# Token-major feed-forward for the last two batches, freely bound PSUM banks, packed gates, another load order

### What is the reference?

```python
def act_quant(x):
    scale = 127.0 / jnp.clip(jnp.max(jnp.abs(x), axis=-1, keepdims=True), 1e-05)
    return jnp.clip(jnp.round(x * scale), -128, 127) / scale
def weight_quant(w):
    scale = 1.0 / jnp.clip(jnp.mean(jnp.abs(w)), 1e-05)
    return jnp.clip(jnp.round(w * scale), -1, 1) / scale
...
h = bit_linear(x, w1)                                  # 128 -> 512, x and w1 quantised
h = depthwise_conv1d(h.transpose(0, 2, 1), conv_w, conv_b)   # 3 taps along the 64 tokens
h = _silu(h.transpose(0, 2, 1))
return bit_linear(h, w2)                               # quantised per token again, 512 -> 128
...
x = _layernorm(x + state_space(x))
x = _layernorm(x + cross_attention(x, ctx, mask))
x = _layernorm(x + feed_forward(x))
```

### Which lines change?

- The 8 fixed banks become 7 whose uses are listed freely in `bank_uses`, in the order of TensorE's calls; the eighth (`pIdle`) takes the filler products.
- Batches 2 and 3 do the feed-forward token-major, one tile of 128 tokens at a time. The convolution is folded into the first product: three copies of `w1`, each scaled by one tap, split in high and low halves (`taps_hi`, `taps_lo`), against the tokens shifted by -1, 0 and +1 (`shifts`). A tile is then one bank of 128 tokens x 512 hidden channels, and the largest value is one reduction along the free axis. The copies lie in buffers that head pairs and projections no longer need. Batch 3 also goes through memory and attention one tile at a time (`C3a`, `C3b`), and the last two batches are stored by tile.
- The two gate halves are projected into one bank and each later step takes 512 columns at once.
- All of x and the gate weights are loaded ahead of the head weights, x of batches 1 to 3 in one transfer.
- The calls of every engine stand in a new order, with 14 `keep_warm` calls in place of 70.

```diff
+class Chain:
+    def __init__(self, name, n, tiles, sem, steps):
+        self.n, self.tiles, self.i, self.name = n, tiles, n % 2, name
+        self.cols = slice(128 * tiles[0], 128 * tiles[-1] + 128)
+        self.key = (n,) if len(tiles) == NT else (n, tiles[0])
+        self.sem = {eng: sem(f"{name}_{eng}") for eng in steps}
+        self.at = {step: (self.sem[eng], k + 1) for eng, names in steps.items() for k, step in enumerate(names)}
...
+        shifts = sb("shifts", [128, 3, 128])
+        taps_raw = P[0][:, 0:6, :].rearrange("p a b -> p (a b)").rearrange("p (k f) -> p k f", k=3)
+        taps_hi, taps_lo = (G[:, 0:12, :].rearrange("p a b -> p (a b)").rearrange("p (k f) -> p k f", k=3) for G in (G_hi, G_lo))
+        near_hi, near_lo = ([G[:, 12:15, :].rearrange("p a b -> p (a b)"), vg[:, 0:3, :].rearrange("p a b -> p (a b)")]
+                            for G, vg in ((G_hi, wvg_hi), (G_lo, wvg_lo)))
+        bias_row = P[0][0:1, 12:14, :].rearrange("p a b -> p (a b)")
...
-            "DEC": [("G", 0)] + [("UNIT", n, s) for n in batches for s in range(S)] + [(use, N - 1) for use in ("XQ",) + late_d],
+            "DEC": [("VAL0", 0), ("H2", 0), ("PAIR", 3, 4), ("PAIR", 3, 7), ("M", 3, 0), ("DEC", 3, 1), ("H0", 1),
+                 ("OUT", 3, 0), ("VV", 3, 0), ("ACC", 3, 0)],
...
-            load_x(0)
+            load_x(mine(0), first_loaded)
             load(early_s[:, :], early, early_loaded)
+            load(wvg[:, :, :], w_vg, vg_loaded)
+            load_x(slice(NT, TILES), rest_loaded)
             load_heads(0)
-            load(wvg[:, :, :], w_vg, vg_loaded)
-            load_x(1)
-            load_x(2)
-            load_x(3)
...
+            store_tile(F2a)
+            store_tile(F2b)
+            store_tile(F3a)
+            store_tile(F3b)
...
+            def fold_low(k):
+                pool.wait_ge(taps_high, k + 1)
+                pool.tensor_tensor(taps_lo[:, k, :], taps_raw[:, k, :], taps_hi[:, k, :].bitcast(F32), ALU.subtract).then_inc(taps_low, 1)
...
+            def gate_tanh(n):
+                bank = bank_of["GATE", n]
+                bank.wait(act, ("GATE", n))
                 if n >= 2:
                     act.wait_ge(Yg_ready.sem, Yg_ready.at(n - 2))
-                act.activation(gT[n % 2][:, j, :], bank.t[:, 0:W], ACT.Tanh, scale=0.5).then_inc(g_tanh.sem, 1)
+                act.activation(flat(gT[n % 2][:, :, :]), bank.t[:, :], ACT.Tanh, scale=0.5).then_inc(g_tanh.sem, 1)
...
+            def fold_high(k):
+                bank = bank_of["TAPS", k]
+                act.wait_ge(bank.read, bank.number["TAPS", k])
+                for use in (("PAIR", 3, HH - 2), ("PAIR", 3, HH - 1)):
+                    bank_of[use].wait(act, use)
+                act.activation(taps_hi[:, k, :], taps_raw[:, k, :], ACT.Copy).then_inc(taps_high, 1)
...
+            def tile_high(f):
+                bank, t = bank_of["XQ", *f.key], f.tiles[0]
+                bank.wait(act, ("XQ", *f.key))
+                if f.n == 2:
+                    for use in (("PAIR", 3, HH - 2), ("PAIR", 3, HH - 1), ("GATE", 3)):
+                        bank_of[use].wait(act, use)
+                else:
+                    before = bank_of["H", f.n - 1, t]
+                    before.wait(act, ("H", f.n - 1, t))
+                f.then(act.activation(near_tokens(f, 0), bank.t[:, 0:384], ACT.Copy), "xq_hi")
+            def tile_tanh(f):
+                bank, t = bank_of["H", *f.key], f.tiles[0]
+                bank.wait(act, ("H", *f.key))
+                f.then(act.activation(hidden(f), bank.t[:, :], ACT.Tanh, scale=0.5), "tanh")
+            def tile_silu(f):
+                bank = bank_of["H", *f.key]
+                bank.wait(act, ("H", *f.key))
+                bank.done(act.activation(hidden(f), bank.t[:, :], ACT.Silu))
+            def tile_integers(f):
+                bank, t = bank_of["QT", *f.key], f.tiles[0]
+                bank.wait(act, ("QT", *f.key))
+                down = DOWN_BEFORE[f]
+                down_bank = bank_of["DOWN", *down]
+                down_bank.wait(act, ("DOWN", *down))
+                bank.done(act.activation(qi[:, :, col(t)], bank.t[:, :].rearrange("p (c l) -> p c l", c=FB), ACT.Copy, bias=-MAGIC))
...
+            def fold_taps(k):
+                bank = bank_of["TAPS", k]
+                bank.wait(dve, ("TAPS", k))
+                dve.wait_ge(bank_of["M", 2, S - 1].filled, bank_of["M", 2, S - 1].fill_number["M", 2, S - 1])
+                bank.done(dve.tensor_tensor(taps_raw[:, k, :], bank.t[:, :], w1[:, :].bitcast(F32), ALU.mult))
+            def tile_low(f):
+                bank, t = bank_of["XQ", *f.key], f.tiles[0]
+                f.wait(dve, "xq_hi")
+                bank.done(dve.tensor_tensor(near_tokens(f, 1), bank.t[:, 0:384], near_tokens(f, 0).bitcast(F32), ALU.subtract))
+            def tile_silu(f):
+                bank = bank_of["H", *f.key]
+                f.wait(dve, "tanh")
+                bank.done(dve.scalar_tensor_tensor(hidden(f), hidden(f), 1.0, bank.t[:, :], ALU.add, ALU.mult))
+            def tile_largest(f):
+                bank, t = bank_of["H", *f.key], f.tiles[0]
+                dve.wait_ge(bank.read, bank.number["H", *f.key])
+                f.then(dve.tensor_reduce(um[f.i][:, t:t + 1], hidden(f), AX.X, ALU.max, apply_absolute_value=True), "um")
+            def tile_step(f):
+                t = f.tiles[0]
+                f.wait(dve, "um")
+                f.then(dve.tensor_scalar(ud[f.i][:, t:t + 1], um[f.i][:, t:t + 1], 2e-5 if f.n == 2 else 1e-5, 1.0 / 127.0, ALU.max, ALU.mult), "ud")
...
+            def tile_round(f):
+                t = f.tiles[0]
+                f.wait(dve, "us")
+                f.then(dve.tensor_scalar(hidden(f), hidden(f), us[f.i][:, t:t + 1], MAGIC, ALU.mult, ALU.add), "rounded")
+            def tile_sum(f):
+                bank, t = bank_of["DOWN", *f.key], f.tiles[0]
+                f.wait(dve, "uscale")
+                bank.wait(dve, ("DOWN", *f.key))
+                dve.wait_ge(x3_ready[f.n - 2], 1) if f.n - 2 < 2 else None
+                bank.done(dve.scalar_tensor_tensor(r3[f.i][:, t, :], bank.t[:, 0:128], um[f.i][:, t:t + 1], x2[f.i][:, t, :],
+                                                   ALU.mult, ALU.add))
...
+            def near_transposed(f):
+                bank = bank_of["XQ", *f.key]
+                quantised[f].wait(pe, "xq")
+                pe.wait_ge(pads_set, 4)
+                bank.turn(pe, ("XQ", *f.key))
+                bank.fill(pe.matmul(bank.t[:, 0:384], xq[f.i][:, f.tiles[0], :], flat(shifts[:, :, :]), start=True, stop=True))
+            def taps_spread(k):
+                bank = bank_of["TAPS", k]
+                pe.wait_ge(w1_ready, 1)
+                bank.turn(pe, ("TAPS", k))
+                for c in range(FB):
+                    src = fcw[:, c, k:k + 1] if k < 3 else fcb[:, c:c + 1]
+                    last = pe.transpose(bank.t[:, col(c)], src.broadcast_to([128, 128]), id_f)
+                bank.fill(last)
+            def tile_up(f):
+                bank, xbank, t = bank_of["H", *f.key], bank_of["XQ", *f.key], f.tiles[0]
+                taps_bank = bank_of["TAPS", 3]
+                pe.wait_ge(taps_bank.read, taps_bank.number["TAPS", 3])
+                bank.turn(pe, ("H", *f.key))
+                pe.matmul(bank.t[:, :], ones[0:1, :], bias_row, start=True, stop=False)
+                pe.wait_ge(taps_low, 3)
+                pe.wait_ge(xbank.read, xbank.number["XQ", *f.key])
+                for k in range(3):
+                    hi, lo = (near_tokens(f, low)[:, col(k)] for low in range(2))
+                    w_hi, w_lo = taps_hi[:, k, :], taps_lo[:, k, :]
+                    pe.matmul(bank.t[:, :], hi, w_hi, start=False, stop=False)
+                    pe.matmul(bank.t[:, :], hi, w_lo, start=False, stop=False)
+                    last = pe.matmul(bank.t[:, :], lo, w_hi, start=False, stop=(k == 2))
+                bank.fill(last)
+            def tile_rounded_transposed(f):
+                bank = bank_of["QT", *f.key]
+                f.wait(pe, "rounded")
+                bank.turn(pe, ("QT", *f.key))
+                for c in range(FB):
+                    last = pe.transpose(bank.t[:, col(c)], hidden(f)[:, col(c)], id_f)
+                bank.fill(last)
...
-            quantised_transposed(3)
...
-            ffn_up(3, 1)
-            ffn_up(3, 0)
-            ffn_up(3, 2)
-            ffn_up(3, 3)
...
+            attention_scores(C3a)
...
+            near_transposed(F2a)
+            near_transposed(F2b)
+            ffn_down(1)
+            tile_up(F2a)
+            tile_up(F2b)
+            near_transposed(F3a)
+            tile_rounded_transposed(F2a)
+            near_transposed(F3b)
+            tile_up(F3a)
+            tile_up(F3b)
+            tile_down(F2a)
+            tile_rounded_transposed(F3a)
```

(90 more changed lines are left out.)

1550 lines of the change are left out of this document (753 added, 797 removed), and 15 rows, old and new, of the table bank_uses.

### What did one profiled run look like?

The page is one execution under the profiler, slowest core; times in us unless marked ns, Lnnn a source line. Parts: engine busy times, 40 slices in busy tenths (PEclk is TensorE's granted clock), DMA queues, the critical chain, the costliest instruction groups (busy, mean ns, idle before and its releaser), DMA issues.

```text
span 159.5 us, 3625 instructions; the slowest of 8 cores (155.4 to 159.5 us)
## 1 busy us (share of the span) xinstructions
PE 137.3 (86%) x1306; PEld 97.4 (61%) x1306; DVE 103.9 (65%) x342; ACT 97.3 (61%) x251; POOL 60.8 (38%) x104
## 2 busy tenths in 40 slices
PE   7537899999999999999999999999877778688740
PEld 2236799976856897877879676656653445253310
DVE  0102606338316626269946999998859999999991
ACT  4206627599565674767798898426694425688402
POOL 2324900093500355722266223622624434608222
PEclk9965568799999999999999999999999999999995
DMA  4989980000000000000000000000000000000001
GB/s 107 216 162 276 347 345 4 0 6 0 4 0 4 2 0 4 0 0 6 0 4 0 0 6 0 4 2 0 4 0 0 4 0 2 0 0 2 33 33 66
DMA packets 2565, 6.55 MB, mean 41 GB/s; under 512 B 290, under 2 KB 1442, under 8 KB 2420
## 3 DMA queue, kind: packets, MB, share of 16 engines
q1 hardware_dynamic: 2548, 6.33, 13.9%
HBM read 5.81 MB, written 0.52 MB: 40 GB/s over the span
## 4 chain that ended last, share of the span: by engine, by line
PE 51%; DVE 28%; issue 5%; ACT 5%; DMA 5%; POOL 2%; SPq 1%; POOLq 0%; DVEq 0%; ACTq 0%
PE pM L1673 7%; PE pP L1557 5%; DMA P<-in_wb 5%; PE pP L1558 5%; PE pP L1559 5%; DVE fa L1167 3%; DVE u L1215 3%; PE pDEC L1663 3%; DVE qi L1231 2%; DVE st_c L1069 2%; PE pA L1686 2%; PE pDEC L1661 2%; DVE hm L1189 2%; DVE ML L1038 1%; PE pY L1699 1%
## 5 line engine op out<-in xcount | busy, mean ns | idle before, releaser
L1539 PE MATMUL pC<-warm_src 128*128 128x512 bf16 x82 | 22.3, 416 | 1.7 <-DVE warm_src L939 0.9
L624 ACT ACTIVATE P<-pP 128x512 f32<-128x512 f32 x32 | 18.6, 598 | 8.3 <-PE pP L1559 8.0
L1557 PE MATMUL pP<-xn_hi,G_hi 128*128 128x256 f32 x64 | 20.7, 323 | 0.4 <-ACT P L624 0.4
L1558 PE MATMUL pP<-xn_lo,G_hi 128*128 128x256 f32 x64 | 18.7, 292 | 0.0
L1559 PE MATMUL pP<-xn_hi,G_lo 128*128 128x256 f32 x64 | 18.5, 290 | 0.0
L1673 PE MATMUL pM<-P,xnT 128*64 128x512 f32 x64 | 17.2, 612 | 0.2
L633 ACT ACTIVATE Lm<-pDEC 128x512 f32<-128x512 f32 x16 | 9.6, 599 | 8.9 <-PE pDEC L1663 8.8
L1539 PEld LDWEIGHTS pC<-warm_src 128*128 128x128 bf16 x82 | 8.3, 105 | 10.6 <-issue 2.8
L1038 DVE TENSOR_TENSOR ML<-pM,Lm 128x512 f32<-128x512 f32 x16 | 10.9, 680 | 5.6 <-PE pM L1673 5.6
L1557 PEld LDWEIGHTS pP<-xn_hi,G_hi 128*128 128x128 f32 x64 | 13.1, 204 | 2.3 <-issue 2.2
L1558 PEld LDWEIGHTS pP<-xn_lo,G_hi 128*128 128x128 f32 x64 | 13.1, 204 | 0.0
(11 more groups left out here) (282 smaller groups left out, 373.3 us busy)
## 6 DMA issues: line engine op xcount, KB each, us to landing
later_s<-in_later SPq DMA_DIRECT2D x1, 1417.5 KB, 13.7
P<-in_wc SPq DMA_DIRECT2D x2, 512.0 KB, 8.1
P<-in_wb SPq DMA_DIRECT2D x2, 512.0 KB, 9.8
bf_s<-in_bf SPq DMA_DIRECT2D x1, 544.0 KB, 12.4
x_s<-in_x SPq DMA_DIRECT2D x4, 128.0 KB, 9.3
ctxT<-in_ctx_t SPq DMA_DIRECT2D x1, 512.0 KB, 13.9
out_x<-x_s SPq DMA_DIRECT2D x4, 128.0 KB, 1.8
wvg<-in_w_vg SPq DMA_DIRECT2D x1, 256.0 KB, 8.9
```

Of the source, the lines that this page charges most:

```text
L624: last = act.activation(P[n % 2][:, 2 * k:2 * k + 2, :], bank.t[:, :].rearrange("p (h l) -> p h l", h=2), ACT.Copy)
L1539: pe.matmul(bank.t[:, :], warm_src[:, 0:1].broadcast_to([128, 128]), warm_src[:, 0:1].broadcast_to([128, 512]), start=True, stop=True)
L1557: pe.matmul(dst, w_hi, x_hi, start=True, stop=False)
L1558: pe.matmul(dst, w_hi, x_lo, start=False, stop=False)
```

### What were the times without the change?

| | before |
|---|---|
| median of 3 runs | 160.93 us (160.66 to 161.15) |
| the profiled execution | 161.26 us |
| its span, slowest core (core 1) | 159.5 us |
| spans of all 8 cores | 155.4 to 159.5 us |
| TensorE busy | 137.3 us (86%) |
| VectorE busy | 103.9 us (65%) |
| ScalarE busy | 97.3 us (61%) |
| GpSimd busy | 60.8 us (38%) |

### What was expected?

The prediction took VectorE to bound the kernel from 119 us on; its saving of 6.4 us, with the start within 1 us either way and the middle hardly moving, gave 160.9 - 6.4 = 154.5 us, range 149.5 to 160 us.

### What happened to the run time?

The kernel now needs 3.9% more time.

The changed kernel takes 166.94 us (166.37 to 168.52) against 160.80 us for the kernel before, a ratio of 1.039 (95% interval 1.030 to 1.048): 6.1 us slower. The profiled execution took 166.57 us, with a span of 164.6 us on its slowest core.

The account below looks back on a forecast made before the run.

Parts of the forecast that it names:

- From 119 us on VectorE bounds the kernel: From 119 us to the end: VectorE is busy 20.31 of 20.60 us, then 16.21 of 17.70 us.
- VectorE saves about 6.4 us in its bound stretch: Feed-forward of batches 2 and 3: token-major work in place of channel-major saves VectorE about 6.4 us.
- the 17.8 us counted: VectorE's channel-major feed-forward work before the change: 8.9 us a batch, 17.8 us for batches 2 and 3.
- 1.6 us for the whole tile: VectorE's estimated token-major work on one tile, part of 7.8 us for four tiles.
- some 2.2 to 2.6 us: TensorE's time for a token-major tile of nine 512-column products; about 10 us in all against 2 us.
- the filler that goes leaves room for that: TensorE from 119 us on: dropping filler makes room for the tile products, about 10 us in all.
- From the last tile's tokens to the end: Tail of the kernel, transfer through store: 16 to 17 us, against 19.9 us before.
- Filler as room: From 119 us on, 17.1 us of TensorE's activity is filler, whose removal leaves room for real products.
- between 1 us lost and 1 us won: Kernel start: head weights arrive 2 to 3 us later but projections fill the wait; net -1 to +1 us.
- hardly moves: The stretch up to 105 us, full of TensorE work, hardly changes.
- The strongest way to the other side: Later head weights shift the TensorE-bound middle 3 us and tile products queue: 163 us; slower had chance 0.10.

### Why was the prediction wrong?

It forecast 154.5 us, 6.4 us faster, and 166.94 us were measured, 6.1 us slower than before. **The main cause is that the change put a queue of real products into the end of the kernel and at the same time took away the filler that held TensorE's clock.** With 18 filler products put back between 120 and 133 us the kernel took 162.73 us, so 4.2 of the 6.1 us are the clock. The other 1.9 us are a gain that did not come and a later start: at full clock the new tail was hardly shorter than the old one (21.3 against 22.2 us from the third batch's quantised tokens to the last product), and it begins 3.6 us later. In the median core that makes 2.8 us; the slowest core of the kernel before was itself late. Point by point:

**"From 119 us on VectorE bounds the kernel": right for the kernel before, and the ground on which the sum failed.** That an engine is full says what a microsecond taken from it is worth only until the next engine is full. After the change VectorE has 2.51 of 6 us of work from 138 to 144 us and TensorE 6.00, and VectorE stands idle for 3.42 us there, on the slowest core, until the first tile has come through TensorE at half clock and then ScalarE. With the clock held up it is different again: VectorE has 5.91 of 6 us from 132 to 138 us and still bounds the stretch up to the last tile's tokens. Two of three products of every tap left out changed that stretch from 9.6 to 9.5 us, no more.

**"VectorE saves about 6.4 us in its bound stretch": the term that was mis-sized.** Its busy time went from 103.9 to 103.0 us, 0.9 us. With the filler put back, the way from the third batch's tokens to the last tile's tokens took 9.6 us in place of 8.0 us, so the stretch that VectorE bounds grew. The traces show three reasons, without a split of the 5.5 us among them. First, the means of single instructions (0.41 and 0.47 us) were added up as if they came one behind the other, but successive ones overlap. Before the change:

```profile
150.77 1.07 DVE L1215 TENSOR_TENSOR u<-u,pDEC 128x256 f32<-128x256 f32 x3
```

Three take 1.07 us, 0.36 us each, so the channel-major work was worth less than the 17.8 us counted. Second, a tile has three small steps (scale, its inverse, the output scale) of 0.15 to 0.2 us besides its reductions, twice as many as before because there are two tiles. Its split, largest value and rounding alone (0.56, 0.69 and 0.48 us) come to 1.7 us, where the forecast had 1.6 us for the whole tile, so these steps were hardly counted. Third, VectorE waits inside instructions for GpSimd, which splits the folded taps in three subtractions of 1.27 us: beside one of them two rescalings of the third batch's tokens took 1.47 us in place of 0.47 us, beside another two operations of the norm took 1.74 us in place of 0.60 us.

**A tile takes TensorE "some 2.2 to 2.6 us", and "the filler that goes leaves room for that": right for the nine products, wrong for the tile and for the room.** The nine products of a tile take 2.3 us at full clock. But the tile takes 3.3 us, because the bias product, one row against 512 columns, costs 1.05 us and was left out of the list, and the shifting product costs 0.65 us more: with both the four tiles come to some 16 us and not 10. Without the bias products, and with the filler, the kernel took 160.55 us, 2.2 us less, at par with the kernel before. So the queue is on the path, but only at the very end: 1.6 of 4.2 us came through, nearly all of it behind the last tile's tokens, and VectorE's steps stand close behind it.

**From the last tile's tokens to the end, forecast as 16 to 17 us: near.** It was 17.5 us on every core, with or without filler, against 19.9 us before, and 16.0 us without the bias products. What spoiled the sum lies ahead of these tokens. They were ready 7.7 us later than before in the median core (144.2 against 136.5 us), and 5.3 us later with the filler put back.

**Filler as room: the assumption behind these steps, and the one that failed first.** The prediction counted 17 us of filler as TensorE's spare time. It was also what kept the clock up. In the changed kernel TensorE has 4.05 of 6 us of work from 126 to 132 us, the granted clock falls to 0.50, the lower of its two levels (1.2 and 2.4 GHz), and the first tile then takes 5.9 in place of 3.3 us. VectorE's fixed order has a step of this tile ahead of the next tokens, so they wait: the way from the third batch's tokens to the last tile's took up to 13.8 us, in place of 9.6 us with the filler back. The Trainium skill, "TensorE: Matmul & The Clock Gate", section "What's actually happening", says that the throttled state is the default and activity releases it, and by that rule a tail with its filler taken out is a tail at half clock wherever the real work is thin; the trace agrees here, and the prediction had no term for it. The loss goes by the work that meets the low clock: in the kernel before, with 61 filler products out and the clock at 0.50 from 132 us to the end, the way from the third batch's tokens to the last product took 23.6 in place of 22.2 us, 1.4 us longer, as TensorE's work there is thin.

**At the start "between 1 us lost and 1 us won", and a middle that "hardly moves": wrong.** In the median core the first product from the head weights starts at 16.1 in place of 10.4 us, and the last head values come 3.6 us later than before. In between TensorE is nearly full in both kernels, so it makes up only 2.1 us. The changed kernel on core 4 at the start:

```profile
6.40 5.81 PE L1733 MATMUL pIdle<-warm_src 128*128 128x512 bf16 x14
14.76 0.41 PE L1746 MATMUL pM<-early_s,xs 128*128 128x128 f32 x2 [2.55 <-DVE xs L1072]
...
16.43 1.92 PE L1765 MATMUL pM<-P 128*128 128x128 f32 x8
```

TensorE stands behind the transpose of the last batch of x. The loads alone are not it: the kernel before with only the load order changed started its head products at 13.1 us, so the weights do come 2.7 us later as forecast, but it had the tokens only 1.2 us later and took 161.07 us, not clearly more than before. Nor can they be taken back alone: the changed kernel with filler and the old order of loads took 168.14 us, 5.4 us more, as its calls want x first. What remains, some 2.4 us, goes with the new order of calls at the start, which was not taken apart: it is argued from the waits, not shown.

**The strongest way to the other side was named, and its price was near.** "The later head weights shift the TensorE-bound middle by 3 us and the nine-product tiles queue one behind the other, eating the gain at the end, 163 us": with the clock held up, the kernel took 162.73 us. It had too small a chance, and the clock came on top. That the price fits is in part luck: the later weights alone shift the third batch's tokens by 1.2 us and not by 3 us, the rest of the 3.6 us goes with the new calls.

The folding of the taps was the last piece: cut to 16 of 512 columns, with filler, the kernel took 161.12 us, 1.6 us less than with filler alone, as it lies in the stretch in which VectorE is full; the third batch's tokens came 1.3 us earlier. Without bias products and with the folding cut, the two gains together gave 159.45 us, 0.6% below the kernel before. What bounds that last state was not taken further.

### What carries over to other kernels?

Before filler products are dropped because real work comes, look at the stretch just ahead of that work: if the filler held the clock there, the real work can start at half clock, as here, and now it is on the path. Price an exchange between engines on both sides, with the whole instruction list of the new form (bias product, shifts, scale steps), by the time from one start to the next and not by the mean length of one. And when a product list is tuned together with its loads, expect neither to be worth anything, or harmless, without the other.

### What did the runs show of the hardware?

- The clock can fall in a stretch of real products, and stay down. With filler and one product a tap, core 3 had it at 0.50 from 138 to 150 us, after TensorE was busy for 4.90 of 6 us in the stretch ahead, and it did not rise although TensorE was then busy 5.94 and 6.00 of 6 us. With three products a tap and the same filler it stayed at 1.00 after 5.16 of 6 us; in the kernel before, with its filler, it stayed at 1.00 with TensorE busy 3.94 of 6 us from 138 to 144 us. So the busy time of a stretch does not tell it alone. Taking away products from a queue made the kernel 1.4 us slower. Why the clock did not rise again sooner stays open.
- A product with one row of weights is no cheaper for it: 1.05 us for one row against 512 columns in full float32 (two records in the trace), beside 0.65 us for 128 rows against 384 columns in the same form, and 0.23 us for 128 rows against 512 columns in the reduced form.
- One operation of GpSimd of 1.27 us stretched two of VectorE's from 0.47 to 1.47 us without any idle time in the profile: such a wait reads as a slow instruction.
